# Gram products of a chunk computed two chunks ahead, the leaf product moved directly behind the decays, and q's products formed in place in PSUM

## The edit

- `gram_heads` of chunk m + 2 now runs in chunk m, ahead of `z_state`, into `bank_t` instead of `bank_p`; its copy and SP's chain (`grams_of`) go with it. `cross_heads` of chunk m + 1 runs at the end of chunk m. `grams` of a chunk is still loaded one chunk ahead, by `load_grams`.
- On POOL the leaf product stands directly behind the decays, and `beta_k` (kb) is made inside `prepare`, after the spans of 2.
- On DVE the products of q's rows with the prefixes are written over the PSUM bank that they read, and added from there. `tmpq` and `tmps` are gone; `level_q` signals after the add instead of after the product.

```diff
@@ -516,12 +516,10 @@
         tmp = sb("tmp", HT)
-        tmpq = sb("tmpq", HT)
         uc = sb("uc", HT)
...
         us = sb("us", HT)
-        tmps = xn[:, 9 * HID:11 * HID]
         wk = two("wk", HT)
@@ -715,6 +713,13 @@
+            def load_grams(c, m=None):
+                if m is not None:
+                    sp.wait_ge(cs_mm.sem, cs_mm.at(m, 2))
+                sp.dma_start(grams[c][:].rearrange("p (q n) -> p q n", q=6),
+                             flat(gq_dram, 0, (2 * P, P), (GP, 6), (1, P))).then_inc(gq_in[c], 32)
             def grams_of(r, c, m=None, turns=None):
@@ -725,8 +730,6 @@
                     sp.wait_ge(gram_in[1 - c], turns * 32)
-                    sp.wait_ge(gq_in[1 - c], turns * 32)
-                    sp.wait_ge(kqd_in[1 - c], turns * 32)
                 sp.wait_ge(gram_out.sem, gram_out.at(r, 16 * GRAM_OUT))
@@ -744,8 +747,18 @@
                 if m is not None:
-                    sp.wait_ge(u_ready.sem, u_ready.at(m, 0))
+                    sp.wait_ge(u_ready.sem, u_ready.at(m + 1, 0))
                 sp.dma_start(leafm[c][:], flat(leaf_dram, 0, (0, P), (1, LM))).then_inc(leaf_in[c], 32)
+                sp.wait_ge(gram_spread.sem, gram_spread.at(r, 16 * GRAM_PARTS))
+                if m is not None:
+                    sp.wait_ge(c_mm.sem, c_mm.at(m + 1, 0))
+                sp.dma_start(gram[c][:, 0:4 * P], flat(g8_dram, 0, (4 * P, P), (1, 4 * P))).then_inc(gram_in[c], 16)
+                sp.dma_start(gram[c][:, 4 * P:8 * P].rearrange("p (q n) -> p q n", q=4),
+                             flat(g16_dram, 0, (2 * P, P), (GP, 4), (1, P))).then_inc(gram_in[c], 16)
+                if turns is not None:
+                    load_grams(1 - c, m)
+                    sp.wait_ge(gq_in[1 - c], turns * 32)
+                    sp.wait_ge(kqd_in[1 - c], turns * 32)
                 for i, k in ((2, 4), (1, 2)):
@@ -754,20 +767,10 @@
                                  flat(gram_dram, CH, (ROW + 1, HT), (1, 1))).then_inc(gq_spread.sem, 16)
-                sp.wait_ge(gram_spread.sem, gram_spread.at(r, 16 * GRAM_PARTS))
-                if m is not None:
-                    sp.wait_ge(c_mm.sem, c_mm.at(m, 0))
-                sp.dma_start(gram[c][:, 0:4 * P], flat(g8_dram, 0, (4 * P, P), (1, 4 * P))).then_inc(gram_in[c], 16)
-                sp.dma_start(gram[c][:, 4 * P:8 * P].rearrange("p (q n) -> p q n", q=4),
-                             flat(g16_dram, 0, (2 * P, P), (GP, 4), (1, P))).then_inc(gram_in[c], 16)
                 sp.wait_ge(gq_spread.sem, gq_spread.at(r, 16 * GQ_PARTS))
                 if m is not None:
-                    sp.wait_ge(wk_ready.sem, wk_ready.at(m, 0))
+                    sp.wait_ge(wk_ready.sem, wk_ready.at(m + 1, 0))
                 sp.dma_start(kqd[c][:], flat(kqd_dram, 0, (0, P), (1, HT))).then_inc(kqd_in[c], 32)
-                if m is not None:
-                    sp.wait_ge(cs_mm.sem, cs_mm.at(m, 2))
-                sp.dma_start(grams[c][:].rearrange("p (q n) -> p q n", q=6),
-                             flat(gq_dram, 0, (2 * P, P), (GP, 6), (1, P))).then_inc(gq_in[c], 32)
@@ -777,21 +780,22 @@
             grams_of(0, 0)
+            grams_of(1, 1, turns=1)
...
                     for c in range(2):
-                        grams_of(n * 2 + c + 1, 1 - c, n * 2 + c, n + 1)
+                        grams_of(n * 2 + c + 2, c, n * 2 + c, n + 1 + c)
...
             for c in range(2):
-                turns = NCH // 2 + 1 - c
+                turns = NCH // 2 + 1
                 sp.wait_ge(leaf_in[c], 32 * turns)
                 sp.wait_ge(gram_in[c], 32 * turns)
-                sp.wait_ge(gq_in[c], 32 * turns)
+                sp.wait_ge(gq_in[c], 32 * (turns - c))
                 sp.wait_ge(kqd_in[c], 32 * turns)
@@ -812,7 +816,13 @@
-            def prepare(r, c, turn, four, first=False):
+            def leaf_matrix(r, c, turn):
+                pool.wait_ge(decay_ready.sem, decay_ready.at(r, 1))
+                pool.wait_ge(leaf_in[c], turn * 32 + 32)
+                pool.tensor_tensor(leafm[c][:], leafm[c][:], decay[:], ALU.mult).then_inc(leaf_ready.sem, 1)
+            def prepare(r, c, turn, four, then=None):
@@ -833,7 +843,8 @@
                 ins.then_inc(decay_ready.sem, 1)
-                if not first:
+                leaf_matrix(r, c, turn)
+                if then is not None:
                     pool.wait_ge(us_ready.sem, us_ready.at(r, -1))
@@ -860,20 +871,15 @@
                         link(ins)
+                    if m == 4 and then is not None:
+                        then()
                 ins.then_inc(span_ready.sem, 1)
                 assert step[0] == POOL_STEPS
-            def leaf_matrix(r, c, turn):
-                pool.wait_ge(decay_ready.sem, decay_ready.at(r, 1))
-                pool.wait_ge(leaf_in[c], turn * 32 + 32)
-                pool.tensor_tensor(leafm[c][:], leafm[c][:], decay[:], ALU.mult).then_inc(leaf_ready.sem, 1)
...
                 beta_k(c, 0)
-            prepare(0, 0, 0, 0, first=True)
-            leaf_matrix(0, 0, 0)
+            prepare(0, 0, 0, 0)
             pool.sem_inc(idx_cp.sem, idx_cp.per)
@@ -894,12 +900,16 @@
                                      ).then_inc(idx_cp.sem, 1)
-                prepare(m + 1, 1 - c, n + c, (2 * b + c + 1) % 4)
-                pool.wait_ge(ktr_mm.sem, ktr_mm.at(m, 1))
-                if q is not None:
-                    pool.wait_ge(idx_cp.sem, idx_cp.at(q, b + 1))
-                    pool.wait_ge(y_mm.sem, y_mm.at(q, b * PER + 2 + c))
-                beta_k(c, n + 1)
+                def next_beta_k():
+                    pool.wait_ge(ktr_mm.sem, ktr_mm.at(m, 1))
+                    if q is not None:
+                        pool.wait_ge(idx_cp.sem, idx_cp.at(q, b + 1))
+                        pool.wait_ge(y_mm.sem, y_mm.at(q, b * PER + 2 + c))
+                    beta_k(c, n + 1)
+                prepare(m + 1, 1 - c, n + c, (2 * b + c + 1) % 4, next_beta_k)
                 if q is not None:
@@ -966,7 +975,7 @@
                     a, g = h % 4, h // 4
-                    mm = pe.matmul(bank_p[a * CH:(a + 1) * CH, g * ROW:(g + 1) * ROW].rearrange(
+                    mm = pe.matmul(bank_t[a * CH:(a + 1) * CH, g * ROW:(g + 1) * ROW].rearrange(
                         "p (x t) -> p x t", x=2), kb[c][:, h * CH:(h + 1) * CH], kq3(c)[:, :, h, :],
@@ -1114,7 +1123,7 @@
-                pe.wait_ge(cs_used.sem, cs_used.at(r, 1))
+                pe.wait_ge(q_step.sem, q_step.at(r, 2))
                 for g in range(2):
@@ -1148,11 +1157,6 @@
-                    pe.wait_ge(in_done[rc], (n + c) * 16 + 16)
-                    pe.wait_ge(x_cp.sem, x_cp.at(m, 0))
-                    pe.wait_ge(cs_used.sem, cs_used.at(m, 0))
-                    gram_heads(r, rc)
-                    cross_heads(m, c)
                     pe.wait_ge(z_ready.sem, z_ready.at(m, 2))
@@ -1163,7 +1167,6 @@
                     state_sum(m, 3)
-                    pe.wait_ge(gs_cp.sem, gs_cp.at(r, 1))
                     pe.wait_ge(x_cp.sem, x_cp.at(m, 4))
@@ -1187,16 +1190,25 @@
                     fours_turn(m)
+                    pe.wait_ge(in_done[c], n * 16 + 32)
+                    gram_heads(m + 2, c)
                     z_state(r, rc)
                     small_sum(m, rc if b or c or q is not None else 0, 1)
+                    pe.wait_ge(gs_cp.sem, gs_cp.at(m + 2, 1))
                     level_turn(m, 4, uc, 4)
...
                     experts(q, b, c, 3)
+                    pe.wait_ge(q_step.sem, q_step.at(m, 3))
+                    cross_heads(m + 1, rc)
+            pe.wait_ge(in_done[1], 16)
+            gram_heads(1, 1)
             pe.wait_ge(zeros, 2)
...
             z_cross()
+            cross_heads(0, 0)
+            pe.wait_ge(gs_cp.sem, gs_cp.at(1, 1))
@@ -1232,7 +1245,15 @@
                 act.wait_ge(gram_out.sem, gram_out.at(r, 0))
-                copy(gs[:], bank_p[:, 0:4 * ROW]).then_inc(gs_cp.sem, 1)
+                copy(gs[:], bank_t[:, 0:4 * ROW]).then_inc(gs_cp.sem, 1)
+            def cross_copy(m):
+                act.wait_ge(x_mm.sem, x_mm.at(m, 1))
+                for a in range(4):
+                    rows = slice(a * CH, (a + 1) * CH)
+                    copy(cross4[rows, :, a], bank_p[rows, 256:512].rearrange("p (g n) -> p g n", g=4)
+                         ).then_inc(x_cp.sem, 1)
@@ -1338,12 +1359,6 @@
                 m = n * 2 + c
-                act.wait_ge(x_mm.sem, x_mm.at(m, 1))
-                gram_copy(m + 1)
-                for a in range(4):
-                    rows = slice(a * CH, (a + 1) * CH)
-                    copy(cross4[rows, :, a], bank_p[rows, 256:512].rearrange("p (g n) -> p g n", g=4)
-                         ).then_inc(x_cp.sem, 1)
                 act.wait_ge(o_ready.sem, o_ready.at(m, 0))
@@ -1374,10 +1389,14 @@
                 turned_fours(m)
+                gram_copy(m + 2)
                 z_copy(m, c)
...
                 experts(q, b, c, 3)
```

(44 more changed lines are left out.)

## What the kernel has to compute

```python
xn = _layernorm(x, axis=-1)
x = x + attention(xn, ...) + experts(xn, ...)

# attention: 16 heads, keys, queries and values of 128 channels
q = silu(dwconv_causal(xn @ Wq.T))     # also k (times 128 ** -0.5) and v
a = sigmoid(xn @ Wa.T + ba)            # one decay per head and channel of v
beta = sigmoid(xn @ Wb.T + bb)         # one per head
def step(St, inp):
    kt, qt, vt, at, bt = inp
    Sk = jnp.einsum('bhij,bhj->bhi', St, kt)
    err = Sk - vt
    Sn = at[..., None] * St - (bt[..., None] * err)[..., None] * kt[:, :, None, :]
    ot = jnp.einsum('bhij,bhj->bhi', Sn, qt)
    return (Sn, ot)
# 2048 steps in order; then layernorm per head, a sigmoid gate, @ Wo.T

# experts: 16, the top 4 of each token by softmax of their logits
h = silu(g) * u                        # 448 hidden channels
y = jnp.einsum('neh,ech,ne->nc', h, W_down, dense_w)
```

## Where the time went without the edit

| what | value |
| --- | --- |
| time, median of 3 runs | 3376.39 us |
| time of the profiled execution | 3349.22 us |
| its span | 3347.4 us |
| PE busy | 2728.2 us (82%) |
| DVE busy | 2362.0 us (71%) |
| ACT busy | 1595.9 us (48%) |
| POOL busy | 2171.6 us (65%) |
| POOL idle before the leaf product (L870), until the DMA of leafm | 342.4 us over 65 |
| from 706 to 3034 us: DVE, POOL busy | 1689.30, 1726.71 us |
| granted TensorE clock there | 0.90 |
| DVE idle from 1045 to 3060 us, until ACT's xn of the experts | 180.2 us |

### Profiler output for the unedited kernel

One profiled execution on the slowest core, in us unless ns is written; L12 is line 12 of the kernel. 1 busy time (PEld: TensorE's weight loads), 2 busy tenths in 40 slices (PEclk: granted clock), 3 DMA queues, 4 the chain that ended last, 5 costly groups with the idle time before them and its releaser, 6 DMA issues. The chain is left out here.

```text
span 3347.4 us, 65555 instructions
## 1 busy us (share of the span) xinstructions
PE 2728.2 (82%) x17728; PEld 2166.0 (65%) x17728; DVE 2362.0 (71%) x7232; ACT 1595.9 (48%) x3734; POOL 2171.6 (65%) x2987
## 2 busy tenths in 40 slices
PE   5999999557668877878788778878878888876899
PEld 3888888445456666666566666656766666665465
DVE  2888888666777776777677677767777776875455
ACT  2666666423434443444345444444444444443565
POOL 0555555478888766776678667767767776785122
PEclk7999999766889898999889899989899888998999
DMA  8534445545667676676666766667667766765653
GB/s 326 189 125 162 152 134 179 175 97 130 135 137 213 163 183 154 193 177 163 181 164 178 172 159 200 177 163 183 177 166 172 199 180 157 191 185 148 242 197 130
DMA packets 545239, 578.28 MB, mean 173 GB/s; under 512 B 253440, under 2 KB 461568, under 8 KB 524288
## 3 DMA queue, kind: packets, MB, share of 16 engines
q1 hardware_dynamic: 472944, 307.07, 37.2%
q0 software_dynamic: 18528, 140.79, 13.9%
q10 hardware_dynamic: 53424, 126.51, 11.6%
HBM read 421.63 MB, written 156.84 MB: 173 GB/s over the span
## 5 line engine op out<-in xcount | busy, mean ns | idle before, releaser
L1417 DVE TENSOR_TENSOR bank<-bank,tmp 128x112 f32<-128x112 f32 (+8 forms) x1984 | 482.6, 243 | 69.5 <-DVE tmp L1414 0.6
L414 DVE SCALAR_TENSOR_TENSOR st<-bank,cw,st 128x256 f32<-128x256 f32 x1152 | 463.0, 476 | 95.8 <-ACT st L380 95.8
L870 POOL TENSOR_TENSOR leafm<-leafm,decay 128x1792 f32<-128x1792 f32 x65 | 258.9, 3983 | 342.9 <-DMA leafm<-leaf_dram 342.4
L1414 DVE TENSOR_TENSOR tmp<-leafm,bank 128x112 f32<-128x112 f32 (+6 forms) x1792 | 398.1, 222 | 113.7 <-issue 33.2
L435 POOL TENSOR_TENSOR st<-st,sg 128x768 f32<-128x768 f32 x129 | 233.2, 1808 | 241.1 <-ACT sg L369 231.8
L345 PE MATMUL bank<-xn,w 128*128 x1536 | 359.3, 383 | 21.8 <-DVEq L400 21.8
L1055 PE MATMUL bank<-gram,uts 128*128 128x256 f32 x512 | 178.3, 454 | 210.3 <-ACT uts L1223 190.6
L1000 PEld LDWEIGHTS bank<-xn,wblk 128*112 128x112 f32 x2688 | 332.0, 186 | 23.1 <-issue 13.7
L1289 ACT ACTIVATE state<-state,tot 128x128 f32<-128x128 f32 x1024 | 313.2, 389 | 54.3 <-DVE state L1417 54.3
L1000 PE MATMUL bank<-xn,wblk 128*112 128x128 f32 x2688 | 336.4, 280 | 0.0
L345 PEld LDWEIGHTS bank<-xn,w 128*128 128x128 f32 x1536 | 292.1, 190 | 67.0 <-issue 21.9
(11 more groups left out here) (181 smaller groups left out, 5800.9 us busy)
## 6 DMA issues: line engine op xcount, KB each, us to landing
spill<-st SPq DMA_DIRECT2D x136, 640.0 KB, 7.1
inb<-spill ACTq DMA_DIRECT2D x66, 1024.0 KB, 5.3
leafm<-leaf_dram SPq DMA_DIRECT2D x65, 896.0 KB
gram<-g_dram SPq DMA_DIRECT2D x130, 256.0 KB
grams<-gq_dram SPq DMA_DIRECT2D x65, 384.0 KB
nb<-betas ACTq DMA_DIRECT2D x66, 256.0 KB, 5.6
ospill<-ob ACTq DMA_DIRECT2D x66, 256.0 KB, 3.3
kqd<-kqd_dram SPq DMA_DIRECT2D x65, 256.0 KB
```

Source lines behind the costliest of these rows:

```text
L414: ins = dve.scalar_tensor_tensor(out=acc, in0=taps_ps[h % 2][i][:, tap:tap + BLK].rearrange("p (c t) -> p c t", c=CPP), scalar=cw[:, w0:w0 ...
L870: pool.tensor_tensor(leafm[c][:], leafm[c][:], decay[:], ALU.mult).then_inc(leaf_ready.sem, 1)
L1414: return dve.tensor_tensor(o, x, y, ALU.mult)
L1417: return dve.tensor_tensor(o, x, y, ALU.add)
```

## On the chip

Change in run time: +6.9%.

The changed kernel took 3595.99 us, the median of 10 runs (3588.01 to 3614.64), against 3364.2 us for the kernel before beside it (3349.34 to 3381.44). The ratio is 1.0693, with a 95% interval of 1.0659 to 1.0727. The profiled execution has a span of 3600.9 us.

The account below looks back on a forecast made before the run. It took the recurrence's serial chain, with DVE issuing adds in order, to bound 64 chunks of 36.9 us. Savings of 50, 16 and 20 us sum to 86, so about 3290; the ring takes back a few: 3298, range 3240 to 3370.

Parts of the forecast that it names:

- The all-SBUF adds: DVE's adds with all operands in SBUF, in the recurrence: 82 us excess over 64 chunks, removed by a PSUM operand.
- lie on the chain: Smalls and fours adds, 50 of the 82 us, lie on the serial chain; of the level adds half counted, 16 us.
- The ring: Gs copy to leaf product 22.4 us, leaf product 4.0, first spans, kb, grams and copy about 7.5: 34 us.
- It should bind seldom: The new loop through grams, leaf product and kb, just under a chunk, would rarely hold and take back a few us.
- The strongest way to slower: DMA chain lengthens by 4 us beside the input load; ring, 38 us a chunk, holds up z_state: 3446 us.
- Gram products off the chunk's start, with DVE's waits for the experts: At the start of each chunk: moving the gram products away, with DVE's waits for the experts there, saves 20 us.

## Review

### Why the prediction was wrong

The cause of the 7% is that the change closed one loop over the chunks and lengthened another, and each now turns in about 40 us where a chunk had taken 36.8. The first runs from the gs copy (ScalarE copies a chunk's grams out of PSUM) through the gram DMAs to `leafm`, the leaf product, kb (now made behind it), the gram products of the next chunk and their copy: 19.6 + 7.2 + 9.8 + 4.3 = 40.9 us. The second is SP's own serial order of DMA issues and landings: 39.0 us a chunk after, 31.8 before. The measured period was 40.8 us; 64 x 4.0 us is 256 us, and the kernel lost 232. With POOL's order put back alone the kernel was at 1.106 of the time before, with SP's order shortened alone at 1.083, with both at 1.002. Either loop alone keeps the kernel slower; with both shortened none of the loss is left. Each of the two edits alone made the changed kernel slower still, so the loss can't be split between the loops. Another way to cut the first loop, kb made ahead of the leaf product, left 1.049; there kb waited for its betas, and SP's order was as long as before that edit (39.6 us).

- **The all-SBUF adds: cause right, worth wrong.** The prediction took 82 us of excess in DVE's adds with two SBUF operands, of which 66 on the chain. With their operand in PSUM, in the kernel before with this part alone, the adds took 289 ns for 128 columns and 421 for 256, where they had averaged up to 562 and 940. DVE was busy for 78 us less over the whole execution, so the excess was sized well. But the time fell only by 0.4%, 14 us by the ratio (3394.87 us against 3412.5). Between 1045 and 3060 us DVE's waits grew in its place, that for the leaf product from 14.1 to 51.6 us. The failed step is that this excess would "lie on the chain": the leaf DMA chain and TensorE were close behind DVE. The Trainium skill, in "SBUF — State Buffer", section "Who interferes with whom", says that a DVE instruction with two SBUF inputs contends with a GpSimd instruction that reads SBUF. The trace agrees: beside POOL's 4.00 us leaf product such an add took 4.34 us, and after the change, with the operand in PSUM, none of these adds took over 434 ns.
- **The ring: named, but too short.** The prediction saw the first loop and put it at 34 us, just under a chunk. It was 40.9. The step from gs copy to leaf product was taken from one chunk, 22.4 us; its mean in the kernel before was 17.3 + 8.8 = 26.1 us, and 26.8 after, of which SP's lateness at the gs copy is about 1. Of the rest, 11.5 us were counted and 14.1 measured, since kb also waits for the expert block and the gram products for their place on TensorE. "It should bind seldom" is the failed step: POOL waited for `leafm` in all 49 chunks between 1045 and 3060 us, and with SP's chain shortened and this loop left the kernel was still at 1.083. The strongest way to slower that the prediction named, this ring holding up z_state, was one of the two causes, but for another reason than it gave: it expected the DMA steps to lengthen by 4 us, and from mean to mean they lengthened by 0.7. It put that way at 3446 us; with the second loop the time came to 3596.
- **SP's chain: not seen at all.** The prediction put no term for it. SyncE (SP) issues a chunk's DMAs in one fixed order and waits for landings between them. The change put a wait for `grams` to land into the middle of them (344.5 us in 50 chunks) and the q spreads behind the large loads, so that SP went from 239.3 us of waiting for gs copies to 51.6. Where the ring was cut and this chain left, SP came 28.7 us late to the gs copy and the kernel was 10.6% slower.
- **Gram products off the chunk's start, with DVE's waits for the experts, 20 us:** no gain shows in the time. The kernel with both loops shortened has this part and the adds in PSUM and is at 1.002, the adds alone in the kernel before at 0.996. DVE's wait for the experts did shrink there, from 180.2 to 162.6 us between 1045 and 3060 us, but SP's own chain still held that kernel: SP had to wait for only one gs copy, for 2.0 us. What the part is worth with no such chain was not measured.
- **The clock: seen, not needed.** The prediction had no term for it. Where z_state (TensorE's products with the state, behind the gram products) followed a late kb, in the stretch from 1601.2 to 1608.3 us, the granted clock was 0.50 (1.2 GHz) and it took 7.09 us; TensorE had stood idle for 3.94 us before the gram products. Before the change it took 3.68 us at 1.00 in the chunk at 1632 us. On average z_state took 5.5 us after and 4.2 before. But with kb made ahead of the leaf product z_state took 3.8 us, never over 6, at a mean clock of 0.907 (0.904 before the change), and that kernel was still at 1.049; so the loss doesn't need the slow z_state. How much of the 232 us it adds was not isolated.

What stays open: why SP's chain grows from 39 to 43.6 us when POOL's order is put back. One reading is that its DMAs land later beside others: the input loads took 9.7 us there, 8.6 in the changed kernel and 5.3 before the change. No run tests it.

### What to carry to other kernels

Before work is moved a step ahead in a loop, write down every closed chain over the iterations that it becomes part of, the serial order of a DMA-issuing queue among them, and add up each with the mean of the trace, not with one iteration: a chain put at 34 us under a period of 37 leaves no room for error. Behind the change, look at the waits along the chain rather than at its sum, which equals the period anyhow. When two chains have about the same length, undoing one can show nothing or make it worse, as here, so repair both before you call either innocent. A stretched instruction on a busy engine is worth only the distance to the next chain behind it; here 78 us of DVE time bought some 14.

### What the runs showed that I had not expected

- A queue can be the bottleneck while the DMA engines have time left: SP's chain filled the period after the change, 39.0 us a chunk, though the DMA engines were busy 0.57 of the time between 1045 and 3060 us, less than the 0.68 before. From the issue of the spread of single elements into `kqd_dram`, the last of q's spreads, SP took 7.7 us on average to the issue of the load that needs them all. (In the kernel before it took 11.2 us, but there other loads are issued in between.)
- The load of betas, 256 KB, lands after 5.6 us in the kernel before and 9.5 in the changed one (medians). With kb made ahead of the leaf product, POOL waited 334.4 us for it in 40 chunks between 1045 and 3060 us, and DVE 314.6 us for the spans behind it; that kernel stayed at 1.049.
- Shortening SP's chain alone made the changed kernel slower, 1.083 against 1.069. From the issue of the leafm load to the leaf product it then took 9.1 us instead of 7.2, with the q spreads beside that load; this is the largest growth among the loop's steps, and its reason was not tested.
